# LayerNorm ahead of a graph layer: the mean taken off the weight's columns, the root put on the transposed adjacency, the statistics of x moved late

### What is the reference?

```python
def _layernorm(x):                        # eps = 1e-5, no scale and no shift
    m = mean(x); v = var(x)
    return (x - m) / sqrt(v + eps)
# edge_row = src, edge_col = dst, edge_val = edge_weight
HW   = _layernorm(x) @ W_gnn
out  = segment_sum(edge_weight[:, None] * HW[dst], src, num_segments=1024)
x    = x + relu(out + bias)
x    = x + ffn(_layernorm(x))             # two-level softmax routing, top 2 of 4 twice,
                                          # sum over 16 experts of tw[:, e] * ((silu(xn @ W1[e]) * (xn @ W3[e])) @ W2[e])
```

### What was edited?

W_gnn has its column means taken off before it is split: since sum over d of (x - m) W equals sum over d of x (W - column mean of W), raw x can be multiplied, and the row factor 1/sqrt(v + eps) of node n is put on the row n of the transposed adjacency, as `aTh` and `aTl` are made. The column sums come from four float32 matmuls with a matrix of ones (`column_sums`), and four VectorE instructions centre the weight in place (`gnn_weight_centred`). Raw x is transposed as it lands; `normalize` and `xn1` are gone. The first two statistics of x are taken in batch 12, the others in the adjacency stage. The first product, HW's tile 0, is made as a whole ahead of batch 3, with the `wgl` terms last; the products of the other tiles come one batch earlier; of the last tile one sixth is in batch 15, two behind it, and three behind the first two transposes of `adj`. The load of W1 is issued behind the small loads. Allocations and names of semaphores are left out here.

```diff
-        ROUND = {2: [("x", 0), ("x", 1)], 4: [("x", 2), ("hw", 0)], 5: [("x", 3)]}
+        ROUND = {0: [("x", 0), ("x", 1)], 2: [("x", 2)], 3: [("hw", 0)], 4: [("x", 3)]}
         for t in range(4, NT):
-            ROUND[2 * t - 1] = [("x", t)]
+            ROUND[2 * t - 2] = [("x", t)]
+        for t in range(1, 7):
+            ROUND[2 * t + 3] = [("hw", t)]
+
+        TAKE = {1: [("x", 0), ("x", 1)], 3: [("x", 2)], 4: [("hw", 0)]}
+        for t in range(3, NT):
+            TAKE[2 * t - 1] = [("x", t)]
         for t in range(1, 6):
-            ROUND[2 * t + 4] = [("hw", t)]
-
-        TAKE = {2: [("x", 0), ("x", 1)], 5: [("hw", 0), ("x", 2)]}
-        for t in range(3, NT):
-            TAKE[2 * t] = [("x", t)]
-        for t in range(1, 6):
-            TAKE[2 * t + 5] = TAKE.get(2 * t + 5, []) + [("hw", t)]
+            TAKE[2 * t + 4] = [("hw", t)]
         TAKEN = [u for q in sorted(TAKE) for u in TAKE[q]]
-        NORMALIZE = {1: [0, 1], 3: [2, 3], 5: [4], 7: [5], 9: [6], 11: [7]}
...
+            sp.dma_start(stage[1][:, :].rearrange("p (e a) -> p e a", e=E),
+                         w1.rearrange("e (p k) h -> p e (k h)", k=K)).then_inc(S["d_w1"], 16)
+
             sp.wait_ge(S["wg_lo"], K)
             sp.dma_start(stage[0][:, :].rearrange("p (e a) -> p e a", e=E),
                          w3.rearrange("e (p k) h -> p e (k h)", k=K)).then_inc(S["d_w3"], 16)
...
-            sp.wait_ge(S["tr_ready"], T.index(("x", NT - 1)) + 1)
-            sp.dma_start(stage[1][:, :].rearrange("p (e a) -> p e a", e=E),
-                         w1.rearrange("e (p k) h -> p e (k h)", k=K)).then_inc(S["d_w1"], 16)
...
             def spans():
+                g.wait_ge(S["stat_done"], 2 * 8)
...
             def gnn_weight_rounded(ks):
-                act.wait_ge(S["d_wg"], 16)
                 for k in ks:
+                    act.wait_ge(S["wg_mid"], k + 1)
                     act.copy(wgh[:, k, :], stage[0][:, k * D:(k + 1) * D]).then_inc(S["wg_hi"], 1)
...
-            def normalize(t):
-
-                act.wait_ge(S["norm_ready"], 1 if t < 2 else 2 if t < 4 else 3)
-                if t >= 2:
-                    act.wait_ge(S["tr_ready"], T.index(("x", t - 2)) + 1)
-                act.activation(xn1[:, t % 2, :], x_sb[:, t, :], ACT.Identity, scale=rstd[:, t:t + 1],
-                               bias=bias_n[:, t:t + 1]).then_inc(S["xn_done"], 1)
...
@@ -476,20 +464,14 @@
                 if q == 0:
                     act.wait_ge(S["base_ready"], len(BY_SIZE))
                     act.copy(offs[:, :], base8[0:1, :]).then_inc(S["offs_done"], 1)
-                    roots(0)
-                if q == 1:
-                    roots(1)
-                if q == 4:
-                    roots(2)
-                for t in NORMALIZE.get(q, []):
-                    normalize(t)
-                if q == 1:
-                    gnn_weight_rounded(range(K))
                 for use in ROUND.get(q, []):
                     round_use(use)
                 for use in TAKE.get(q, []):
                     remainder(use)
-                if q == 12:
+                if q == 1:
+                    gnn_weight_rounded(range(K))
+                if q == 14:
+                    roots(0)
                     act.wait_ge(S["nbody_done"], 1)
                     sweeps = act.value_load(nbody[0:1, 0:1], min_val=1, max_val=NKW + 1)
...
-            hw_round(6)
             for u in T:
                 if u[0] == "a":
                     if u[2] == 1:
                         act.wait_ge(S["cb_done"], u[1] + 1)
-                    round_hi(u, aTh[:, u[1], :], tbank(u)[:, :])
+                    if u in (("a", 0, 0), ("a", 2, 0), ("a", 4, 0)):
+                        act.wait_ge(S["rstd_done"], 1 + u[1] // 2)
+                    act.wait_ge(S["tr_ready"], T.index(u) + 1)
+                    act.activation(aTh[:, u[1], :], tbank(u)[:, :], ACT.Copy, scale=rstd[:, u[1]:u[1] + 1])\
+                       .then_inc(S["tr_hi"], 1)
+                    if u == ("a", 1, 0):
+                        roots(1)
+                    if u == ("a", 3, 0):
+                        roots(2)
                     if u == ("a", 1, 0):
                         hw_round(7)
...
             def x_transposes(t):
                 t_begin(("x", t))
-                pe.wait_ge(S["xn_done"], t + 1)
-                v = xn1[:, t % 2, :].rearrange("r (k p) -> r k p", k=K)
+                pe.wait_ge(d_x[t], 16)
+                v = x_sb[:, t, :].rearrange("r (k p) -> r k p", k=K)
                 for k in range(K):
                     ins = pe.matmul(tbank(("x", t))[:, k * P:(k + 1) * P], v[:, k], ident[:, :], is_transpose=True,
                                     start=k == 0, stop=k == K - 1)
                 ins.then_inc(S["tr_ready"], 1)
+
+            def column_sums():
+
+                pe.wait_ge(S["tr_done"], 1)
+                pe.wait_ge(S["d_wg"], 16)
+                for k in range(K):
+                    ins = pe.matmul(bank[7][:, :], ones[:, :], stage[0][:, k * D:(k + 1) * D], start=k == 0, stop=k == K - 1)
+                ins.then_inc(S["wg_sum"], 1)
             def take(use):
@@ -647,23 +644,29 @@
                 if sixth == 0:
                     if t == 0:
-                        pe.wait_ge(S["wg_lo"], K)
+                        pe.wait_ge(S["edge_copied"], 2)
                     pe.wait_ge(S["tr_done"], LO.index(("x", t)) + 1)
                     if t >= 2:
                         pe.wait_ge(S["hw_lo"], t - 1)
                 for m in (2 * sixth, 2 * sixth + 1):
-                    k = m // 3
-                    a, w = ((nTh, wgh), (nTl, wgh), (nTh, wgl))[m % 3]
+
+                    k, term = (m // 3, m % 3) if t else (m // 2, m % 2) if m < 2 * K else (m - 2 * K, 2)
+                    if t == 0 and term == 0:
+                        pe.wait_ge(S["wg_hi"], k + 1)
+                    if t == 0 and term == 2:
+                        pe.wait_ge(S["wg_lo"], k + 1)
+                    a, w = ((nTh, wgh), (nTl, wgh), (nTh, wgl))[term]
                     ins = pe.matmul(bank[6 + t % 2][:, :], a[:, t % 3, k, :], w[:, k, :],
                                     start=m == 0, stop=m == 3 * K - 1)
                 if sixth == 5:
                     ins.then_inc(S["hw_ready"], 1)
...
-            BETWEEN = {1: [(0, None), (1, None)], 3: [(0, i) for i in range(6)] + [(2, None)]}
-            for t in range(1, NT - 1):
-                BETWEEN[2 * t + 2] = [(t, 0), (t, 1), (t, 2)] + ([(t + 2, None)] if t + 2 < NT else [])
-                BETWEEN[2 * t + 3] = [(t, 3), (t, 4), (t, 5)]
+            BETWEEN = {2: [(2, None)]}
+            for t in range(1, NT):
+                BETWEEN[2 * t + 1] = [(t, 0), (t, 1), (t, 2)] + ([(t + 2, None)] if t + 2 < NT else [])
+                BETWEEN[2 * t + 2] = [(t, 3), (t, 4), (t, 5)]
+            BETWEEN[NB - 1] = [(NT - 1, 0)]
...
+            x_transposes(0)
+            x_transposes(1)
             for g, (t0, size, _) in enumerate(GROUPS):
                 q = t0 // BT
                 step, w = SHAPE[q][1:]
+                if g == 1:
+                    column_sums()
+                if t0 == 3 * BT:
+                    for sixth in range(6):
+                        x_product(0, sixth)
...
-                if q == 12 and t0 % BT == 0:
+                if q == 14 and t0 % BT == 0:
                     pe.wait_ge(S["nbody_done"], 1)
                     sweeps = pe.value_load(nbody[0:1, 0:1], min_val=1, max_val=NKW + 1)
-            for sixth in range(6):
-                x_product(NT - 1, sixth)
+            x_product(NT - 1, 1)
+            x_product(NT - 1, 2)
...
             pe.wait_ge(S["nbody_done"], 2)
             a_transposes(("a", 0, 0))
             a_transposes(("a", 1, 0))
+            for sixth in range(3, 6):
+                x_product(NT - 1, sixth)
...
             def roots(i):
                 v.wait_ge(S["std_done"], i + 1)
                 r = slice(*ROOTS[i])
-                link(v.reciprocal(rstd[:, r], std[:, r]))
-                if i in (0, 1, 2):
-                    v.scalar_tensor_tensor(bias_n[:, r], mv[:, r, 0], -1.0, rstd[:, r], ALU.mult, ALU.mult)\
-                        .then_inc(S["norm_ready"], 1)
+                if i < 3:
+                    v.reciprocal(rstd[:, r], std[:, r]).then_inc(S["rstd_done"], 1)
+                    v.wait_ge(S["rstd_done"], i + 1)
+                else:
+                    link(v.reciprocal(rstd[:, r], std[:, r]))
...
+            def gnn_weight_centred(k):
+
+                w = stage[0][:, k * D:(k + 1) * D]
+                v.scalar_tensor_tensor(w, bank[7][:, :], -1.0 / D, w, ALU.mult, ALU.add).then_inc(S["wg_mid"], 1)
...
-            x_stats((0, 1)).then_inc(S["std_req"], 1)
             onehots(2)
             parts(2, 0)
+            v.wait_ge(S["offs_done"], 1)
+            windows(0)
+            windows(1)
             move(2)
             parts(2, 1)
+            windows(2)
             for q in range(NB):
```

(58 more changed lines are left out.)

### What did one profiled run look like?

One profiled execution on the slowest core, in us unless ns is written; L12 is line 12 of the kernel. 1 busy time (PEld: TensorE's weight loads), 2 busy tenths in 40 slices (PEclk: granted clock), 3 DMA queues, 4 the chain that ended last, 5 costly groups with the idle time before them and its releaser, 6 DMA issues.

```text
span 215.8 us, 3460 instructions
## 1 busy us (share of the span) xinstructions
PE 193.8 (90%) x1227; PEld 156.5 (73%) x1227; DVE 147.3 (68%) x321; ACT 97.7 (45%) x236; POOL 37.6 (17%) x94
## 2 busy tenths in 40 slices
PE   2323699999999998999999999999999999999993
PEld 1113578788888786888888888688886788786882
DVE  7997998999997843333329895789727896155222
ACT  7848889999999422424220012251224710132100
POOL 8650000000000028994000000860000000000000
PEclk9999999999999999999999999999999999999999
DMA  4940330000002300050000000000000002200022
GB/s 173 383 122 2 102 97 0 3 0 3 2 3 80 116 6 0 6 192 0 0 0 3 0 0 0 0 3 0 0 0 0 5 0 97 97 0 3 0 97 97
DMA packets 5969, 9.12 MB, mean 42 GB/s; under 512 B 1344, under 2 KB 1728, under 8 KB 5952
## 3 DMA queue, kind: packets, MB, share of 16 engines
q1 hardware_dynamic: 5808, 8.83, 12.1%
q10 hardware_dynamic: 144, 0.07, 0.1%
HBM read 6.80 MB, written 2.10 MB: 41 GB/s over the span
## 4 chain that ended last, share of the span: by engine, by line
PE 85%; DVE 11%; issue 1%; ACT 1%; DVEq 0%
PE bank L601 21%; PE bank L732 21%; PE bank L657 11%; PE bank L697 11%; PE bank L818 10%; PE bank L725 3%; DVE statn L951 2%; PE bank L762 2%; DVE stats L978 2%; PE bank L803 1%; PE bank L627 1%; DVE wgl L964 1%; DVE onehot L941 1%; DVE moving L999 1%; PE bank L773 1%
## 5 line engine op out<-in xcount | busy, mean ns | idle before, releaser
L467 ACT ACTIVATE statn<-onehot,w_res 128x128 bf16<-128x128 bf16 x128 | 39.4, 409 | 0.5 <-DVE onehot L941 0.3
L697 PE MATMUL bank<-moving,statn 128*128 128x72 bf16 (+19 forms) x464 | 33.9, 226 | 5.7 <-DVE moving L999 4.9
L697 PEld LDWEIGHTS bank<-moving,statn 128*128 128x128 bf16 x464 | 27.3, 104 | 14.0 <-DVE moving L999 7.5
L732 PE MATMUL bank<-hwh,aTh 128*128 128x512 f32 x64 | 26.0, 407 | 1.0 <-DVE aTl L913 1.0
L913 DVE TENSOR_TENSOR aTl<-bank,aTh 128x512 fp32r<-128x512 f32 x16 | 10.5, 688 | 22.2 <-ACT aTh L396 22.2
L732 PE MATMUL bank<-hwl,aTh 128*128 128x512 f32 x64 | 25.1, 393 | 0.0
L732 PE MATMUL bank<-hwh,aTl 128*128 128x512 f32 x64 | 24.9, 390 | 0.0
L951 DVE TENSOR_TENSOR statn<-onehot,w 128x1024 bf16<-128x1024 bf16 x32 | 21.4, 697 | 0.1
L396 ACT CAST aTh<-bank 128x512 fp32r<-128x512 f32 x16 | 8.9, 587 | 23.3 <-PE bank L725 23.2
L992 DVE TENSOR_TENSOR adj<-adj,bank 128x272 f32 (+15 forms) x35 | 15.2, 435 | 3.8 <-PE bank L697 3.2
L529 ACT ACTIVATE silu<-bank 128x512 f32<-128x512 f32 x8 | 4.8, 598 | 25.3 <-PE bank L601 25.3
(11 more groups left out here) (164 smaller groups left out, 388.0 us busy)
## 6 DMA issues: line engine op xcount, KB each, us to landing
x_sb<-in_x_dram SPq DMA_DIRECT2D x8, 256.0 KB, 6.5
out_dram<-y_sb SPq DMA_DIRECT2D x8, 256.0 KB, 2.0
stage<-in_L_gnn_W_dram SPq DMA_DIRECT2D x1, 1024.0 KB, 6.1
stage<-in_L_ffn_W_dram SPq DMA_DIRECT2D x1, 1024.0 KB, 5.1
biasb<-in_L_gnn_bias_dram SPq DMA_DIRECT2D x1, 256.0 KB, 5.2
dst_i<-in_dst_dram ACTq DMA_DIRECT2D x1, 64.0 KB, 2.2
src_i<-in_src_dram SPq DMA_DIRECT2D x1, 64.0 KB, 2.0
ew<-in_edge_weight_dram SPq DMA_DIRECT2D x1, 64.0 KB, 2.0
```

Of the source, the lines that this page charges most:

```text
L467: ins = act.activation(statn[:, b % 3, 2, i, :], onehot[:, b, i, :], ACT.Copy, scale=w_res[:, 1, b * BT + i:b * BT + i + 1])
L697: ins = pe.matmul(bank[2 + g % HB][:, first + a:first + b], statn[:, q % 3, part, t % BT, :], moving[:, t % MR, a:b], start=part == 0 and ...
L732: ins = pe.matmul(abank(("gnn", t))[:, :], a[:, cb, s * P:(s + 1) * P], bb[:, cb, :], start=first and m == 0, stop=last and m == 2)
```

### How fast was the old version?

| | |
|---|---|
| time, median of 3 runs | 217.48 us (217.38 to 218.02) |
| time of the profiled execution | 217.56 us |
| span in its trace | 215.8 us, mean granted TensorE clock 0.999 |
| TensorE busy, matmul / weight load | 193.8 us (90%) / 156.5 us (73%) |
| VectorE busy | 147.3 us (68%) |
| ScalarE busy | 97.7 us (45%) |
| GpSimd busy | 37.6 us (17%) |
| time TensorE waited for ScalarE's `xn` (L627), once | 5.9 us |
| time TensorE waited for ScalarE's `nTh` (L642), once | 2.0 us |

### What did the forecast say?

Bound by TensorE, almost gapless from 27.78 us, with VectorE and ScalarE feeding it before. Gains 1.8 + 4.0 + 0.5 + 1.2 = 7.5 us, less 2 us, gave 5.5 us: predicted 212.0 us, range 209.6 to 215.2.

### Did it help?

Faster: a run takes 3.9% less time than it did.

The changed kernel takes 209.15 us (median of 4 runs, 208.89 to 209.44) against 217.75 us for the kernel before in the same rounds (4 runs, 217.38 to 218.03): ratio 0.9606, 95% interval 0.9581 to 0.9631. The span of the profiled execution fell from 215.8 to 207.7 us.

The account below looks back on a forecast made before the run.

Parts of the forecast that it names:

- What bounds the kernel: Whole kernel: TensorE almost without a gap from 27.78 us on; before that VectorE and ScalarE feed it, largely idle.
- Batch 3 starts sooner by 1.8 us: Ahead of batch 3: lighter VectorE work lets the batch start near 26.0 instead of 27.78 us, 1.8 us gained.
- the wait for `xn`: VectorE ahead of batch 3: this wait was to go, as part of the 1.8 us earlier start; no size of its own.
- The column sums were taken at 7 us: TensorE ahead of batch 3: column sums cost about 7 us, by 1.19 us for 256 float32 columns, but in idle time.
- The product moved out is worth 4.0 us, the first group 0.5: Around batch 3: first product moves into TensorE's idle time, 4.0 us; batch 3's first group loses 0.5 us more.
- 2 us lost again because VectorE and ScalarE are full: TensorE's full stretch: VectorE and ScalarE, busy 5.00 of 5.00 us, lose their lead and make TensorE wait; 2 us off.
- 1.2 us at the adjacency: Start of the adjacency: half the last product covers rounding and remainder, 1.3 us, less last additions that show: 1.2 us.
- The late statistics fit VectorE's idle time: Adjacency stage: the statistics moved there fit VectorE's idle time; no cost was put on them.
- The strongest way to a slower kernel: Ahead of batch 3: serial chain holds VectorE past 27 us, TensorE's full work starts 3 us later: 219 us; slower, chance 0.05.

### Why was the prediction wrong in its size?

The change gained 8.6 us where 5.5 was forecast. The main cause of the gain is that TensorE's full stretch, which lasts nearly to the end of the kernel, begins sooner and holds less. It holds less because the product of the first row tile is now done while TensorE would wait for VectorE to prepare batch 3; put back behind the first group of that batch, the kernel took 213.8 us instead of 209.15. It begins sooner because VectorE no longer computes statistics of x ahead of and around that batch; with them put back, 213.29 us. With both undone, and raw x, the centred weight and the late roots kept, it took 217.2 us against 217.8 before: all of the gain is gone but 0.6 us, which the runs do not tell from nothing (ratio 0.9958 to 1.0001).

Step by step:

- **What bounds the kernel** was read rightly: TensorE without a gap from 27.78 us on, VectorE and ScalarE ahead of that. TensorE's own work did not shrink (197.4 us busy after, 193.8 before, with 5.2 us of column sums new).
- **Batch 3 starts sooner by 1.8 us** was mis-sized: it started at 24.20 instead of 27.78 us, 3.6 us. This is one of the two steps that failed. The forecast credited VectorE with two pairs of statistics ahead of batch 3 and charged 2.7 us for the centring, which with the wait for `xn` does not visibly add up to 1.8. A third pair stood ahead of the batch too, as VectorE's rows of the kernel before show (`stats` are the statistics, `moving` the window that batch 3 waits for):

```profile
25.82 1.28 DVE L978 BATCH_NORM_STATS2 stats<-x_sb 128x6 f32<-128x512 f32 x2
...
27.23 0.49 DVE L999 TENSOR_TENSOR moving<-iota_win,col 128x704 bf16<-128x704 bf16 x1
```

and of the changed kernel:

```profile
23.00 0.52 DVE L1017 TENSOR_TENSOR moving<-iota_win,col 128x704 bf16<-128x704 bf16 x1
```

With the statistics put back this `moving` started at 27.18 us, so the three pairs are its whole 4.2 us; the centring (2.48 us) cost nothing net, as VectorE had idled 0.99 and 0.50 us in that part before and had made roots and biases there. The batch itself moved by 3.7 us and not 4.2, since in the changed kernel its window was ready at 23.5 us and the product ahead of it held it until 24.20. The column sums were taken at 7 us; the row they were taken from (1.19 us for 256 columns) gives 9.5 for 2048. They took 5.2 us and ended at 14.86, before VectorE came to the centring at 15.41. With one column sum instead of four the batch started at 24.12 us, so at their real length they cost nothing. That a later end costs is seen in one execution where W_gnn landed late and they ended at 16.9 us: the batch started at 25.12.
- **The product moved out is worth 4.0 us, the first group 0.5** was right: 3.99 us less in the full stretch, and the group took 0.54 instead of 1.10 us. Putting the product back cost more than the two, 4.65 us, because it then took 4.97 us.
- **2 us lost again because VectorE and ScalarE are full** was the other step that failed: nothing was lost between batches 4 and 14. Between the first groups of batches 4 and 14 TensorE took 36.7 us after and 37.1 before, with no wait on another engine listed there. A row of 5.00 us busy in 5.00 says that an engine never rested, not how much later its results might come: VectorE's windows for batches 4 to 12 were finished 1.3 to 2.8 us ahead of TensorE's first use of them before, and for batches 4 to 14 still 1.1 to 2.6 us ahead after it; each of the two engines had lost work.
- **1.2 us at the adjacency** was too high: 0.32 us. The lead at the adjacency's first product was 8.45 us, and 3.58 + 3.99 + 0.56 = 8.13 us were there already. The half of the last tile's product behind the first transposes does cover the wait for rounding and remainder, and brought 0.69 us there; with it put ahead of them, a wait of 1.19 us came back and the stretch from batch 3 to the adjacency's first product took 0.98 us longer. But 0.37 us had been lost just before (8.13 against 7.76 us at the first transposes). VectorE's lead ran out in batch 15, whose window was finished at 67.96 us and used at 68.02, and TensorE was busy for 4.45 of 4.80 us there, where before the change it passed the same groups without a gap (stretch, length, busy time and instructions of TensorE first):

```profile
67.50:72.30 4.80, 4.45 (x37) 3.17 (x36) 3.74 (x10) 0.59 (x1) 0.00 (x0) 1.00 0.01 3
```

- **The late statistics fit VectorE's idle time** was nearly right: 0.4 us were lost. From the adjacency's first product to its seventh block TensorE took 22.56 us, against 22.16 before the change and 21.96 with the statistics put back early. The rows of VectorE after the change fit this, with two pairs of statistics between the remainders that TensorE's next transposes need:

```profile
79.53 1.28 DVE L996 BATCH_NORM_STATS2 stats<-x_sb 128x6 f32<-128x512 f32 x2
...
80.95 0.73 DVE L1150 SCALAR_TENSOR_TENSOR aTl<-bank,rstd,aTh 128x512 fp32r<-128x512 f32 x1
81.59 1.28 DVE L996 BATCH_NORM_STATS2 stats<-x_sb 128x6 f32<-128x512 f32 x2
...
83.00 0.72 DVE L1150 SCALAR_TENSOR_TENSOR aTl<-bank,rstd,aTh 128x512 fp32r<-128x512 f32 x1
```

The sum as measured is 3.58 + 3.99 + 0.56 + 0.32 - 0.40 = 8.05 us, the 8.1 us by which the span fell. The strongest way to a slower kernel, a serial chain of column sums, centring and splitting that holds VectorE past 27 us, did not come about: VectorE had finished with that chain at 21.0 us.

The root on the transposed adjacency is not free either, though it costs little here. ScalarE's rounding into `aTh` went from 587 to 688 ns on average, once its scale was a column of `rstd`, and VectorE's remainder from 688 to 746 ns. The Trainium skill, "ScalarE: Activation LUTs", section "What ACT_TABLE_LOAD costs", puts each such pointer operand of an activation at about 93 ns more; the 101 ns here agree. With the statistics put back early, and this scaling kept, the first blocks of the adjacency took no longer than before (21.96 against 22.16 us).

### What carries over to other kernels?

When one engine is full from some point to the end, ask of every instruction in its full stretch whether its operands could be ready in the idle time ahead of it. Here an identity (the mean taken off the weight, the root put on the other factor) mattered because it let a 4 us product start at 19.9 us and not at 27.45; the reordering without it gave 1.0 us, and it without the moves gave 0.6 us, which the runs do not tell from nothing. And before taking a toll off a forecast because a feeding engine is fully busy, read in the timeline how far ahead of its consumer it is, batch by batch: here the lead lasted through batch 14 and ran out in batch 15.

### What did the runs show of the hardware?

TensorE's pace in the early part changes with its granted clock: the same product was made at two paces in one execution. In the profiled execution of the changed kernel (stretch, length, busy time and instructions of each engine; the eighth figure, ahead of the DMA share, is the granted clock):

```profile
16.70:18.70 2.00, 0.10 (x3) 0.00 (x0) 2.00 (x5) 2.00 (x5) 0.00 (x0) 1.00 0.24 80
...
19.60:22.80 3.20, 3.20 (x11) 2.52 (x10) 3.20 (x8) 3.20 (x11) 0.00 (x0) 0.51 0.12 26
22.80:24.20 1.40, 1.40 (x11) 0.95 (x10) 1.40 (x4) 1.40 (x5) 0.00 (x0) 0.90 0.93 284
24.20:67.50 43.30, 43.30 (x462) 35.79 (x459) 42.00 (x88) 38.20 (x113) 2.67 (x4) 1.00 0.05 15
```

TensorE was nearly idle for 2 us, and shortly after, with the product under way, the granted clock fell to 0.51, the level of 1.2 GHz. Eight of the twelve matmuls then came every 0.43 us, the other four every 0.235. The Trainium skill, "TensorE: Matmul & The Clock Gate", section "What's actually happening", names a gate that halves the clock by how busy the array has been; the trace agrees.

Two things were not expected. In the kernel before, the first half of the first product ran at the same half pace:

```profile
28.67 0.78 PE L657 MATMUL bank<-wgh,nTh 128*128 128x512 f32 x1
29.24 0.63 PE L657 MATMUL bank<-wgh,nTl 128*128 128x512 f32 x1
29.67 0.63 PE L657 MATMUL bank<-wgl,nTh 128*128 128x512 f32 x1
30.09 0.63 PE L657 MATMUL bank<-wgh,nTh 128*128 128x512 f32 x1
```

while its granted clock is recorded as 1.00 in that stretch; the distance of the starts, 0.43 us, is the safer reading. And the clock record differs from one execution to the next with little effect: the four runs of the changed kernel had a mean clock of 0.991, 0.992, 1.000 and 1.000 at 209.44, 209.38, 208.92 and 208.89 us, so the dip goes with about half a microsecond.
